# Two chained layer norms taken from one set of statistics, constants split over more semaphores, output stored in halves, and another order table

**Profiler page.** How to read it: one execution, slowest core, us unless ns; L and a number is a source line. 1 busy time by engine, 2 the same in 40 slices (tenths; PEclk the granted TensorE clock), 3 DMA queues, 4 the chain that set the end, 5 groups by cost and what they waited for, 6 DMA issues and landing times.

```text
span 744.9 us, 12051 instructions
## 1 busy us (share of the span) xinstructions
PE 664.4 (89%) x4584; PEld 377.9 (51%) x4588; DVE 404.5 (54%) x956; ACT 295.6 (40%) x353; POOL 74.7 (10%) x86
## 2 busy tenths in 40 slices
PE   2895999999899998999895799999999999999875
PEld 2543333343437735588553453333333388895653
DVE  3535756871661433527725884887437505133657
ACT  1131354366433363243242414544665631314243
POOL 4404601000100001001101100100001001101000
PEclk9998998999889998899996999999999999999999
DMA  7030000000122000320000000000000221300000
GB/s 246 7 115 0 1 1 2 1 1 0 40 75 68 2 1 13 98 72 15 1 1 0 29 1 1 1 1 1 1 1 1 71 72 56 102 2 1 1 1 28
DMA packets 16278, 21.07 MB, mean 28 GB/s; under 512 B 4130, under 2 KB 9339, under 8 KB 15968
## 3 DMA queue, kind: packets, MB, share of 16 engines
q1 hardware_dynamic: 15128, 18.44, 8.0%
q10 hardware_dynamic: 1096, 1.87, 0.7%
HBM read 19.26 MB, written 1.05 MB: 27 GB/s over the span
## 4 chain that ended last, share of the span: by engine, by line
PE 74%; DVE 14%; ACT 6%; issue 3%; DMA 1%; POOL 1%; SPq 0%; POOLq 0%; DVEq 0%
PE pair L894 11%; PE pair L904 7%; PE pair L741 6%; PE pair L882 6%; PE pair L956 5%; PE pair L968 5%; PE pair L841 4%; PE pair L799 4%; PE pair L820 3%; ACT probs L713 2%; PE pair L746 2%; PE pair L858 2%; DVE nm L1150 2%; PE pair L795 2%; PE pair L977 2%
## 5 line engine op out<-in xcount | busy, mean ns | idle before, releaser
L1150 DVE TENSOR_REDUCE nm<-pair 128x2 f32<-128x1024 f32 x128 | 152.2, 1222 | 88.3 <-PE pair L882 87.6
L713 ACT ACTIVATE probs<-pair 128x1024 f32<-128x1024 f32 x128 | 126.9, 1025 | 106.5 <-PE pair L882 54.8
L894 PE MATMUL pair<-q,k 32*128 32x512 f32 x512 | 126.6, 643 | 2.7 <-ACT probs L713 1.6
L882 PE MATMUL pair<-k,q 32*128 32x512 f32 x512 | 125.4, 650 | 3.2 <-ACT k L687 1.7
L637 POOL TENSOR_TENSOR rstd<-vareps,small 128x4 f32<-128x4 f32 x24 | 24.8, 1034 | 615.0 <-DVE vareps L1067 614.9
L894 PEld LDWEIGHTS pair<-q,k 32*128 32x128 f32 x512 | 38.1, 187 | 60.4 <-issue 29.5
L697 ACT ACTIVATE probs<-pair 116x1024 f32<-116x1024 f32 x40 | 39.2, 1022 | 72.8 <-PE pair L841 38.0
L904 PE MATMUL pair<-probs,vx 128*32 128x512 f32 x512 | 63.2, 610 | 0.3 <-ACT probs L713 0.3
L1090 DVE TENSOR_REDUCE nm<-pair 128x6 f32<-128x462 f32 x64 | 37.6, 631 | 30.6 <-PE pair L820 30.5
L706 ACT ACTIVATE probs<-pair 128x1024 f32<-128x1024 f32 (+1 forms) x24 | 22.9, 954 | 67.1 <-PE pair L956 67.1
L956 PE MATMUL pair<-zT,w 128*128 (+1 forms) x352 | 48.9, 282 | 0.0
(11 more groups left out here) (170 smaller groups left out, 862.2 us busy)
## 6 DMA issues: line engine op xcount, KB each, us to landing
w<-in_w SPq DMA_DIRECT2D x44, 256.0 KB, 2.8
w<-in_w SPq DMA_DIRECT2D x2, 1024.0 KB
xa<-in_x SPq DMA_DIRECT2D x4, 256.0 KB, 3.0
out_dram<-xc SPq DMA_DIRECT2D x4, 256.0 KB, 2.3
mask_in<-in_mask SPq DMA_DIRECT2D x4, 154.0 KB, 4.3
w_sb<-in_w ACTq DMA_DIRECT2D x1, 512.0 KB
wqk<-in_wqk ACTq DMA_DIRECT2D x1, 512.0 KB, 7.2
fw<-in_fw SPq DMA_DIRECT2D x2, 256.0 KB
```

Source lines behind the costliest of these rows:

```text
L713: ins = nc.scalar.activation(dst, src, ACT.Exp)
L882: ins = nc.tensor.matmul(one(q, k), v.q1[rows, g, qt * P:(qt + 1) * P], v.k1[rows, g, :], start=True, stop=True)
L894: ins = nc.tensor.matmul(one(q, k), v.k1[rows, g, kt * P:(kt + 1) * P], v.q1[rows, g, :], start=True, stop=True)
L1150: ins = nc.vector.tensor_reduce(heads[:, 2 * cp:2 * cp + 2, MAXROW:MAXROW + 1], two(q)[:], AX.X, ALU.max, negate=True)
```

**Timings so far.**

| what | value |
|---|---|
| median of 3 runs | 747.0 us (739.67, 747.0, 1241.69) |
| the profiled execution | 746.73 us |
| its span, first to last instruction | 744.9 us |
| mean granted TensorE clock over the span | 0.955 of full |
| TensorE matrix products busy | 664.4 us |
| VectorE / ScalarE / GpSimd busy | 404.5 / 295.6 / 74.7 us |

**Task.**

```python
# for each batch b of 4; every name is a (512, 128) array
y  = x + cross_attention0(ln(x), ctx, mask)          # 16 heads of 8
x1 = ln(y)
h  = ln(x1) * g1 + c1                                # a norm of a norm
x2 = x1 + self_attention(h)
x3 = x2 + mixture_of_8_experts(ln(x2) * g2 + c2)     # top 1 of 8, hidden 512
x4 = x3 + cross_attention2(ln(x3), ctx)              # with a distance bias
z  = ln(x4)
s  = z @ router                                      # best 256 of 512 tokens are kept
out = x4 + z + kept(s) * sigmoid(s) * (gelu(z @ fw1 + fb1) @ fw2 + fb2)
```

**Modification.** Five edits go together.

1. Step "stats 2" is gone. "stats 1" makes both reciprocal deviations from the variance v of y: GpSimd raises eight columns instead of four. "norm 1" now reads `xb`, writes `z` with the second deviation; "z 1" follows at once; "norm 2" writes `xc` (which only the residual needs) with the first deviation, after it. The wait on the stored output moves from norm 1 to norm 2, the wait on step "o 0" from norm 2 to norm 1.
2. "out" raises its semaphore after the second and the fourth tile, and SP stores each half by itself.
3. SP issues `ident` before batch 0's inputs. `small`, `squares`, `ident`, `vmask`, the key half of `w3` with `kmask`, the query half of `w3` with `eye3`, and `wv3` have a semaphore each (or each pair); every step waits for what it reads.
4. The two small bias instructions of VectorE move from ahead of all steps into step "ctxk" of batch 0. ScalarE runs one exponential of one column as soon as `small` is there, ahead of its first step.
5. `TURNS` is another table, of 328 numbers for 302 before.

```diff
 "out" in TAKES:  "VS"  ->  "VVS"
-    add("stats", 1); add("norm", 1); add("stats", 2); add("norm", 2); add("residual", 1); add("z", 1)
+    add("stats", 1); add("norm", 1); add("z", 1); add("norm", 2); add("residual", 1)
     add("qp", 1, 0)
...
-TURNS = [0, 1, 3, 1, 1, 1, 4, 4, 1, 1, 7, ...]
+TURNS = [4, 1, 1, 2, 3, 4, 2, 1, 6, 1, 1, ...]
...
+            sp.dma_start(ident[:], t["ident"]).then_inc(consts_eye, 16)
             load(0)
-            sp.dma_start(ident[:], t["ident"]).then_inc(consts, 16)
-            sp.dma_start(vmask[:], t["vmask"]).then_inc(consts_v, 16)
+            sp.dma_start(vmask[:], t["vmask"]).then_inc(consts_vmask, 16)
             load(1)
...
                 elif q.kind == "out":
+                    rows = t["out"][q.b].rearrange("(t p) d -> p t d", p=P)
+                    for k in range(2):
+                        sp.wait_ge(dve_done[q.p], nth("V", q.b, "out") - 1 + k)
+                        sp.dma_start(rows[:, 2 * k:2 * k + 2], sets[q.p].xc[:, 2 * k:2 * k + 2]).then_inc(stored[q.p], 16)
...
@@ gpsimd
-                    pool.wait_ge(consts, 16 * N_CONST)
+                    pool.wait_ge(consts, 16)
-                    nc.gpsimd.tensor_tensor(v.rstd[:], v.vareps[:], halfneg, ALU.pow)
+                    n = 2 * NT if q.a == 1 else NT
+                    nc.gpsimd.tensor_tensor(v.rstd[:, 0:n], v.vareps[:, 0:n], halfneg[:, 0:n], ALU.pow)
...
@@ scalar
+            act.dma_start(squares[:], t["squares"]).then_inc(consts_mask, 16)
+            act.dma_start(w3_sb[:, 0:2], t["w3"][:, 0:2]).then_inc(consts_ctx, 16)
             act.dma_start(kmask[:], t["kmask"]).then_inc(consts_ctx, 16)
+            act.dma_start(w3_sb[:, 2:4], t["w3"][:, 2:4]).then_inc(consts_q, 16)
+            act.dma_start(eye3[:], t["eye3"]).then_inc(consts_q, 16)
+            act.dma_start(wv3[:], t["wv3"]).then_inc(consts_v, 16)
...
+            act.wait_ge(consts, 16)
+            nc.scalar.activation(sets[0].esig[:, 0:1], small[:, 0:1], ACT.Exp)
...
@@ tensor
-            pe.wait_ge(consts, 16 * N_CONST)
+            pe.wait_ge(consts_eye, 16)
...
@@ vector, stats
+                    if a == 1:
+                        nc.vector.tensor_scalar(v.vareps[:, NT:2 * NT], v.meanvar[:, :, 1], 1.0 + EPS, EPS * EPS,
+                                                ALU.mult, ALU.add)
+                    ins = nc.vector.tensor_scalar(v.vareps[:, 0:NT], v.meanvar[:, :, 1], EPS, None, ALU.add)
@@ vector, norm
-                    xin = [v.xa, v.xb, v.xc, v.xa, v.xb, v.xc][a]
-                    dst = v.xc if a == 1 else v.z
+                    xin = [v.xa, v.xb, v.xb, v.xa, v.xb, v.xc][a]
+                    dst = v.xc if a == 2 else v.z
+                    rstd = v.rstd[:, NT:2 * NT] if a == 1 else v.rstd[:, 0:NT]
```

More of the change, by code:

```diff
@@ L66 @@
     "up": "TA", "down": "T", "ys": "A",
[1 row of a table removed]
+    "moe": "TV", "score": "V", "rank": "TV", "fup": "TA", "sigmoid": "A", "fdown": "T", "sum": "V", "out": "VVS",
 }
@@ L174, in first_half @@
     add("norm", 1)
-    add("stats", 2)
+    add("z", 1)
     add("norm", 2)
     add("residual", 1)
-    add("z", 1)
     add("qp", 1, 0)
@@ L419, in __init__ @@
                 self.meanvar = own("meanvar", [P, NT, 2])
-                self.vareps = own("vareps", [P, NT])
-                self.rstd = own("rstd", [P, NT])
+                self.vareps = own("vareps", [P, 2 * NT])
+                self.rstd = own("rstd", [P, 2 * NT])
                 self.ctx_in = own("ctx_in", [SC, D])
@@ L561, in _ @@
                 elif q.kind == "out":
-                    sp.wait_ge(dve_done[q.p], q.count["V"])
-                    sp.dma_start(t["out"][q.b].rearrange("(t p) d -> p t d", p=P), sets[q.p].xc[:])\
-                        .then_inc(stored[q.p], 16)
+                    rows = t["out"][q.b].rearrange("(t p) d -> p t d", p=P)
+                    for k in range(2):
+                        sp.wait_ge(dve_done[q.p], nth("V", q.b, "out") - 1 + k)
+                        sp.dma_start(rows[:, 2 * k:2 * k + 2], sets[q.p].xc[:, 2 * k:2 * k + 2]).then_inc(stored[q.p], 16)
             for k in range(W1_SLOTS):
@@ L680, in _ @@
                 elif q.kind == "q":
+                    if b < 2:
+                        act.wait_ge(dve_set_up, 1)
                     for k in range(2):
@@ L789, in _ @@
                 elif q.kind == "z":
-                    pe.wait_ge(dve_done[q.p], nth("V", b, "norm", [0, 2, 3, 4, 5][a]))
+                    pe.wait_ge(dve_done[q.p], nth("V", b, "norm", [0, 1, 3, 4, 5][a]))
                     ins = transposes(one(q), lambda k: v.z[:, k, :], ident[:])
                 elif q.kind == "q":
+                    if b < 2:
+                        pe.wait_ge(consts_q, 16 * N_Q)
                     pe.wait_ge(act_done[q.p], step(b, "z", 0 if a == 0 else 3).count["A"])
@@ L1006, in link @@
                 dve.wait_ge(chain, links[0])
-            dve.wait_ge(consts, 16 * N_CONST)
-            nc.vector.scalar_tensor_tensor(out=qbias[:], in0=cq3, scalar=QSCALE, in1=unit.to_broadcast([P, 4]),
-                                           op0=ALU.mult, op1=ALU.add)
-            nc.vector.tensor_scalar(qbias1[:], cq1, QSCALE, None, ALU.mult).then_inc(dve_set_up, 1)
             for q in ORDER:
@@ L1019, in _ @@
                 if q.kind == "ctxk":
+                    if b == 0:
+                        dve.wait_ge(consts, 16)
+                        nc.vector.scalar_tensor_tensor(out=qbias[:], in0=cq3, scalar=QSCALE, in1=unit.to_broadcast([P, 4]),
+                                                       op0=ALU.mult, op1=ALU.add)
+                        nc.vector.tensor_scalar(qbias1[:], cq1, QSCALE, None, ALU.mult).then_inc(dve_set_up, 1)
+                    elif b == 1:
+                        dve.wait_ge(consts, 16)
                     for k in range(4):
@@ L1048, in _ @@
                         dve.wait_ge(dve_done[q.p], nth("V", b, "attn", 0))
-                    elif a == 2:
-                        dve.wait_ge(dve_done[q.p], nth("V", b, "norm", 1))
                     elif a == 3:
@@ L1280, in shape_constants @@
     small = {
-        "halfneg": np.full((P, NT), -0.5, np.float32),
+        "halfneg": np.full((P, 2 * NT), -0.5, np.float32),
         "unit": (np.arange(P)[:, None] % 32 == UNITROW).astype(np.float32),
```

48 lines of the change are left out of this document (24 added, 24 removed), and 20 rows, old and new, of tables (TAKES, TURNS).

**Estimate beforehand.** TensorE's list, worked off in written order, was taken to set the time; only its idle and slow-clock time could change. Savings 2.4 + 3.5 + 3.0 + 2.3 + 2.6 + 0.4 - 2.0 + 6.1 = 18.3 from 746.7 gave 728.4 us, range 716 to 742.

**Effect.** Change in run time: -1.3%.

The changed kernel took 733.28 us (median of 6 executions, 730.88 to 736.3), the kernel before beside it 744.86 us (736.57 to 747.08, and one execution of 1241.69). The ratio is 0.987, with a 95% interval of 0.982 to 0.992. Timed again beside other kernels it took 733.52 us against 747.22, ratio 0.981 (0.980 to 0.983). So it is faster by 1.3 to 1.9%. The forecast was 728.4 with a range of 716 to 742: the range held, and the forecast was 4.9 us too low.

What follows compares the result with a forecast made beforehand.

Steps and rivals of the forecast that it cites:

- Start: Start of the kernel: batch 0 comes first on VectorE, so its z is transposed earlier; 2.4 us saved.
- Pair of batch 0: Batch 0's two norms near 60 us: TensorE idle about 3.7 for 6.3, kp wait covered; 3.5 us saved.
- Batches 1 and 3: Their norm chains lie beside batches 0's and 2's self-attention: removal worth nothing by itself, 5.3 us each if cover went.
- Pair of batch 2: Batch 2's two norms near 400 us: shorter waits for batch 1's last norm and 1o, some lost at 2z1; 3.0 us saved.
- Experts and batch 3's start: Logit and hots waits covered, less 0.6 for batch 1's z2: 2.3 us; three waits in batch 3's start covered: 2.6.
- End: End of the kernel: two of four output instructions behind the first store, last store half as large; 0.4 us saved.
- New waits: Places in the new table not walked, whose cover is taken from somewhere: 2.0 us lost, bounds 0 to 6.
- Clock: TensorE's stretches at 1.2 GHz, part given back with shorter idle ahead: 6.1 us saved, bounds 0 to 17.0.
- The idle moves and the clock stays: Rival, chance 0.27: covered waits reappear elsewhere, 6 us of new waits, nothing from the clock; 738.5 us.
- The clock comes back whole: Rival, chance 0.10: all 17.0 us of slow-clock loss returns in place of 6.1; 717.5 us.
- It doesn't do what it says: Rival, chance 0.07: start stays behind batch 1's context step, power doubles, orders equal elsewhere; 742.3 us.
- slower by TensorE's clock: Rival, chance 0.05: more frequent stream changes make more slow stretches; 58 us more slow busy time would give 764 us.

Runs made afterwards that it cites:

- the idle products: Identity products nobody reads, put into TensorE's waits: 13 and 8 in the changed kernel, 728.77 us; 20 and 14 in the kernel before, 739.64 us.
- two small edits: Changed kernel with VectorE's copy of maximum rows right behind the last max step and GpSimd's eight-column power split into two of four: 724.09 us, ratio 0.974.
- the narrow power: Changed kernel with GpSimd raising the second deviation's four columns first, signalling, then the other four: 731.41 us, ratio 0.983.

**Why the prediction was right, and where it was not.**

**Start** (2.4 forecast). 2.0 at z, 2.15 at the first max step. The prediction gave all of it to batch 0's place in VectorE's list. The kernel that waits for all constants shows that this place is enough, and the kernel with the old table that it isn't needed: the size was right, and the cause was only one of two.

**Pair of batch 0** (3.5). The wait went from 6.29 to 3.84, 2.45 where 2.6 was forecast, and the 0.9 for kp is gone. The power of eight took 1.65, forecast 1.7: 0.64 for four columns. That is 0.16 us a column, so of the 1.01 some 0.64 go with the columns and some 0.4 with the instruction. By the GPSIMD Engine Reference of the Trainium skill (Elementwise, side-by-side cycle accounting), as the prediction used it, all four would cost an estimated 0.04; the measurement decides.

**Batches 1 and 3** ("the removal is worth nothing by itself"; without cover 5.3 each). Right against the table of before, and misleading for the change as a whole. The table without the removal lost 5.13 and 5.12 there. So the removal is what pays for the new place of z. The sum was right, as both are in the change.

**Pair of batch 2** (3.0). It gave more, about 5.4. The wait of 4.7 fell to 2.37 as forecast, that of 1.5 to 0.26, that of 1.2 at qp went. The wait of 1.9 for 2z1 was 0.28, because the product beside it ran at 1.2 GHz and took 3.75 us: the clock's loss hid the wait. Behind kp the 0.87 stayed at 0.80, where 0.3 was forecast, and 1.44 is new. And a wait of 2.4 for aux near 427 us, which I hadn't counted, fell to 0.23.

**Experts and batch 3's start** (2.3 and 2.6). No logit wait is left, the one for hots fell from 0.89 to 0.33, and in batch 3's start none is above 0.6. Two waits of 1.4 and 1.8 for other VectorE results are new.

**End** (0.4). 0.5: the half output lands in 1.8 us where the whole one took 2.3. The 2.0 us that the prediction quotes from the Trainium skill (DMA: Bandwidth & Descriptors, Anatomy of one DMA) stand there for transfers that GpSimd issues; this one is issued by SP, lands in less, and its own rows decide.

**New waits** (2.0, bounds 0 to 6). This is the step that failed. "I walked the places above and not the whole table": one new wait alone is 2.96, and those of 1.94, 1.80, 1.44 and 1.40 are new as well, 9.5 in all and above the bound of 6. The idle time still fell by 9.1 in place of 12.2, because waits went that no term had, 2.2 for aux and 1.35 for a z near 198 us among them. So that the sum of the idle time missed by no more than 3.1 is partly luck. Two things make the longest one. VectorE works its list in order and has 6.91 us of the other batch's reductions ahead of a copy of 0.18. And that copy shares something with GpSimd. The second could be read in the trace of before, at another place of the same copy:

```profile
34.78 1.27 POOL L643 TENSOR_TENSOR res<-xa,r_sb 128x512 f32<-128x512 f32 x1
```

```profile
34.92 1.16 DVE L1103 COPY nm<-nm 128x24 f32<-128x24 f32 x1
```

It ends at 36.08, GpSimd's instruction at 36.05, and it takes 1.16 us where the median of its eight is 0.18.

**Clock** (6.1, bounds 0 to 17). The size was right and its parts were not. I gave back half of the first stretch; it got longer (10.2 us at 1.2 GHz from 54.7 to 73). I gave back nothing near 200 and 285; most of 200 came back and part of 285. The end got worse. The prediction took the stretch near 200 us for one that is slow "without a gap". That was a misreading: its row begins at 200.00, and TensorE had stood still for 2.3 of the 2.9 us up to 199.43. One of the two waits there is a logit wait that the prediction itself counted as covered, and it gave the clock back behind the other one (3.5) and not behind this.

That the clock follows long waits is shown by the idle products for the stretches right behind them, best in the changed kernel and its variants: from 54.7 to 73 us the five traces with the wait of 3.84 have a clock of 0.72 to 0.81, the two with 3.21 have 0.91, and the three with the products 1.00. In the kernel before it rests on one trace each. Whether it follows the shorter waits as well, near 200 us and elsewhere, is not settled; the wait of 1.48 near 284 us is followed by the slow clock in one trace and by the full one in another.

The range's own arithmetic is off at its low end: 0.9, 0.7 and 5.45 below 728.4 make 721.4 and not 720. And 58 us more of slow busy time are 1.7 times what rows 2 show (34), not twice. Neither bears on the outcome.

How much of the gain is the clock depends on the execution. The kernel before ran at 0.944 to 0.954 in 29 of the 44 executions timed beside the experiments (median 747.2 us), at 0.959 to 0.961 in 7 (743.2) and at 0.967 to 0.977 in 8 (739.4). The changed kernel's 11 executions are at 0.961 to 0.968. At 0.959 to 0.965 the medians are 743.2 and 733.5: 9.7 us apart at nearly the same clock (at 0.961 to 0.962 alone, with four executions each, 9.9). The remaining 2 to 4 us of the difference of the medians, by which pair one takes, are the clock.

**The rivals.** "The idle moves and the clock stays" (738.5) is half right: new waits came and passed its bound of 6, but others went, the idle sum fell by 9.1, and the clock rose. "The clock comes back whole" (717.5) didn't happen here. With many waits filled the mean clock is 0.984 to 0.989 in all six executions, so most of it can come back. "It doesn't do what it says" and "slower by TensorE's clock" are refuted by the start, the power, and a clock of 0.963.

**What to carry to other kernels.**

When a table of steps is redone, walk the new order of every engine, not only the places where a known wait goes: look for short instructions of one stream queued behind long ones of the other, and move them to where their input is ready. Judge a new order together with the change that it was made for, as either may lose alone. And where TensorE waits for some us again and again, ask what its clock does behind the wait: here two small edits took off 9 us, more of it by the clock than by the waits, and 50 products that nobody reads some 3 more, compared across two chips.

**What the runs showed of the hardware.**

The small VectorE copy of the maximum rows doesn't run beside a GpSimd instruction that started first: it ends some 0.03 us after it, wherever it started. It began at 76.48 and took 1.39 in the changed kernel; at 74.29 and 3.22 with the narrow power; at 34.92 and 1.16 in the kernel before. In the 14 traces it takes longer than 0.2 us twelve times, 0.69 to 3.22, and each time it ends 0.02 to 0.05 us behind a GpSimd instruction that it had met. Everywhere else it takes 0.17 or 0.18; once it met a GpSimd instruction there, which had 0.15 left. The Trainium skill says so in SBUF — State Buffer (SBUF: two separate sides): VectorE, in a mode that uses two ports, and GpSimd share one pair of ports under an exclusive lock that the first one holds for its whole instruction. All twelve rows agree with it; no row shows in which mode the copy ran. VectorE's reductions out of the matrix results (L1168) ran beside GpSimd's copies with 6.91 us for six in one trace and 6.92 in another.

TensorE ran at 1.2 GHz while busy for 7.92 of 7.92 us (199.43 to 207.35 us in the kernel before, clock 0.50). Ahead of that it had been idle for 2.3 of 2.9 us at a clock of 1.00. A busy stretch in a table of clocks is therefore to be read together with the waits just ahead of it.

What stays open: why the end of the changed kernel runs slower than before, why the stretch near 285 us recovers in some executions, whether the slow stretch near 200 us comes of the two waits ahead of it, and why 21 products on top of the two edits gained nothing that can be seen where 50 did.
